# An attention and expert layer on one core: the output projection as three two-part products

### What is the reference?

```python
x = hidden_states                                   # (8, 512, 128)
# attention
h = layernorm(x)
q, k, v = (split_heads(h @ W) for W in (Wq, Wk, Wv))
scores = einsum('bhqd,bhkd->bhqk', q, k) + relative_bias
attn = softmax(scores, axis=-1)
ctx = einsum('bhqk,bhkd->bhqd', attn, v)            # joined to (8, 512, 1024)
x = x + ctx @ Wo                                    # Wo (1024, 128)
# experts
h = layernorm(x)
logits = -sum((h - keys) ** 2) + h @ rw.T + rb
topv, topi = top_k(logits, 4); w = softmax(topv)
hidden = gelu(h @ w1[e].T + b1[e])
x = x + sum over the 4 chosen e of w_e * (hidden @ w2[e].T + b2[e])
```

### What does the change do?

The output weights are loaded into a stretch of the shared buffer (`wo_stage`) and split once into `wo_hi` and `wo_lo`, the context of every pair into `ctxt_hi` (ScalarE) and `ctxt_lo` (VectorE, from a second copy of the context in SBUF that ScalarE makes; in the last two pairs from the bank itself). The projection becomes three products of 128 x 128 x 512 with the weights as the fixed operand. Its result is the transpose of the old one: after the eighth pair ScalarE copies it to SBUF (`copy_out`) and TensorE turns it back in four transposes (`turn_out`). VectorE's subtraction stands behind the third maximum of a step. The auxiliary bank moves from 4 to 3, the queries from 1 to 4, the last turned tile of a step from 4 to 1, and queries are projected ahead of the values. In the tail, the last element's routing begins one block later. The kernel is also built with `dynamic_dma_scratch_size=8192`.

```diff
             return divmod(b * NPR + i - k, NPR)
-        aside_bank, far_bank = banks[4], banks[5]
-        values_bank, queries_bank, keys_bank = banks[5], banks[1], banks[2]
+        aside_bank, far_bank = banks[3], banks[5]
+        values_bank, queries_bank, keys_bank = banks[5], banks[4], banks[2]
...
         def first_bank(v, hh):
-            return (banks[4], banks[7], banks[6], banks[3])[2 * v + hh]
+            return (banks[1], banks[7], banks[6], banks[3])[2 * v + hh]
         def weights_bank(b, i, v, hh):
-            return ps_t[hh] if (b, i) == (LAST, NPR - 1) else banks[1 + 2 * (v - 2) + hh]
+            if (b, i) == (LAST, NPR - 1):
+                return ps_t[hh]
+            if (v, hh) == (3, 1):
+                return banks[4] if (b, i) == (LAST, NPR - 2) else banks[1]
+            return banks[1 + 2 * (v - 2) + hh]
...
             drain()
-        TAIL_PE = {6: 0, 7: 1, 9: 2}
-        TAIL_ACT = {6: 0, 8: 1}
-        TAIL_DVE = {5: (3,), 7: (4, 5, 6), 8: (7, 8, 9), 9: (10, 11, 13, 14), 10: (15, 16)}
-        TAIL_POOL = {1: ("rstd",), 3: ("copy",)}
-        TAIL_POOL.update({8 + q: (q,) for q in range(SCATTERS)})
-        TAIL_POOL[8] = ("weights",) + TAIL_POOL[8]
-        TOTALS = 11
-        TAIL_PLAN_PE = {13: 0, 16: 1, 19: 2, 22: 3}
-        TAIL_PLAN_DVE = {14: 0, 17: 1, 18: 2, 20: 3, 21: 4, 23: 5}
+        TAIL_PE = {7: 0, 8: 1, 10: 2}
+        TAIL_ACT = {7: 0, 9: 1}
+        TAIL_DVE = {LEAD: (0, 1, 2), 6: (3,), 8: (4, 5, 6), 9: (7, 8, 9), 10: (10, 11, 13, 14), 11: (15, 16)}
+        TAIL_POOL = {2: ("rstd",), 4: ("copy",)}
+        TAIL_POOL.update({9 + q: (q,) for q in range(SCATTERS)})
+        TAIL_POOL[9] = ("weights",) + TAIL_POOL[9]
+        TOTALS = 12
+        TAIL_PLAN_PE = {14: 0, 16: 1, 19: 2, 22: 3}
+        TAIL_PLAN_DVE = {15: 0, 17: 1, 18: 2, 20: 3, 21: 4, 23: 5}
         PADS = 20
...
             sp.dma_start(hist[:, 0, :], region).then_inc(ld_r, 16)
             load_strips(2)
-            sp.dma_start(wo_sb[:], wo.rearrange("(n p) d -> p n d", p=P)).then_inc(ld_wo, 16)
+            sp.dma_start(wo_stage, wo.rearrange("(n p) d -> p n d", p=P)).then_inc(ld_wo, 16)
             for g in range(3, len(STRIP_HEADS)):
...
                 act.wait_ge(c_rdy, b * NPR + i + 1)
-                act.activation(ctxt[:, ::-1], ps_a[:], ACT.Copy).then_inc(c_cp, 1)
+                act.activation(ctxt_hi[:, ::-1], ps_a[:], ACT.Copy).then_inc(chi_rdy, 1)
+                if b * NPR + i < NB * NPR - 2:
+                    act.activation(ctxt[:, ::-1], ps_a[:], ACT.Copy).then_inc(c_cp, 1)
+
+            def copy_out(b):
+
+                act.wait_ge(o_rdy, b + 1)
+                act.activation(xt[:], ps_o[:], ACT.Copy).then_inc(out_cp, 1)
...
                     weights_t(*one, 3, 0)
                     weights_t(*one, 3, 1)
+                if i == 1 and exists(b - 1):
+                    copy_out(b - 1)
                 exps(b, i, 2, 0)
+                if (b, i) == (0, 1):
+                    act.wait_ge(ld_wo, 16)
+                    act.activation(wo_hi[:], wo_stage, ACT.Copy).then_inc(wo_hi_rdy, 1)
                 if goes_on(up[0]):
+                    queries_hi(*up, queries_bank)
                     values(*up, values_bank)
-                    queries_hi(*up, queries_bank)
                     keys_hi(*up, keys_bank)
...
                 expert_hi(3, 3)
                 gelu(2, 2)
+                copy_out(LAST)
...
                 return b * NPR + i > 1
+            def context_lo(b, i):
+
+                n = b * NPR + i
+                dve.wait_ge(chi_rdy, n + 1)
+                if n < NB * NPR - 2:
+                    dve.wait_ge(c_cp, n + 1)
+                dve.nop(nofuse=True)
+                whole_c = ctxt if n < NB * NPR - 2 else ps_a
+                backwards = slice(None) if n < NB * NPR - 2 else slice(None, None, -1)
+                dve.tensor_tensor(ctxt_lo[:, backwards], whole_c[:, :], ctxt_hi[:, backwards].bitcast(F32), ALU.subtract)\
+                    .then_inc(clo_rdy, 1)
+
             def residual(b):
-                dve.wait_ge(o_rdy, b + 1)
+                dve.wait_ge(out_rdy, b + 1)
                 dve.tensor_tensor(x_all[:, bass.ds(b * TC, TC), :], ps_o[:].rearrange("p (c d) -> p c d", c=TC),
...
                     weights_lo(2, OTHERS, 6)
                 if (b, i) == (0, 1):
+                    dve.wait_ge(wo_hi_rdy, 1)
+                    dve.tensor_tensor(wo_lo[:], wo_stage, wo_hi[:].bitcast(F32), ALU.subtract).then_inc(wo_rdy, 1)
                     routing_constants(0)
...
                     expert_lo(m, j)
                 if isinstance(m, int):
+                    if m == LEAD:
+                        residual(LAST)
                     for stage_no in TAIL_DVE.get(m, ()):
...
             def step(b, i):
-                up = pair_after(b, i, 1)
+                two, up = before(b, i, 2), pair_after(b, i, 1)
                 scores(b, i, 0, 0)
                 scores(b, i, 0, 1)
                 scores(b, i, 1, 0)
+                if exists(two[0]):
+                    context_lo(*two)
                 scores(b, i, 1, 1)
...
                 turned_lo(0, 0)
                 expert_lo(0, 0)
+                context_lo(LAST, NPR - 2)
                 turned_lo(1, 1)
...
                 finish(0, 0)
                 turned_lo(3, 3)
+                context_lo(LAST, NPR - 1)
                 expert_lo(3, 3)
-                residual(LAST)
                 finish(1, 1)
-                for stage_no in range(3):
-                    route_dve(dve, LAST, stage_no)
...
                     pe.wait_ge(klo_rdy, n + 1)
                     pe.wait_ge(qlo_rdy, n + 1)
+                    if n == 1:
+                        pe.wait_ge(tr_rdy, 1)
+                    if n >= 2:
+                        pe.wait_ge(pt_cp, 4 * (n - 1))
                 elif v == 1:
                     if n == 1:
                         pe.wait_ge(tr_rdy, 4)
-                    if n >= 2:
-                        pe.wait_ge(pt_cp, 4 * (n - 1))
+                    if n:
+                        aside_taken(*before(b, i, 1))
                 elif v == 2:
                     if n:
                         pe.wait_ge(v_cp, n + 1)
-                        aside_taken(*before(b, i, 1))
                 else:
...
                 n = b * NPR + i
                 pe.wait_ge(norm_rdy, TILES * n + 2 * v + hh + 1)
-                if n < NB * NPR - 1:
+                if (v, hh) == (3, 1) and n < NB * NPR - 2:
+                    pe.wait_ge(pt_cp, 4 * n + 1)
+                elif n < NB * NPR - 1:
                     pe.wait_ge(neg_rdy, TILES * (n + 1) + 2 * (v - 2) + hh + 2)
...
                 for hh in range(2):
                     pe.wait_ge(norm_rdy, 2 * v + hh + 1)
-                    if (v, hh) == (0, 0):
-                        pe.wait_ge(neg_rdy, 5)
                     if (v, hh) == (1, 0):
...
             def project_out(b, i):
-                pe.wait_ge(c_cp, b * NPR + i + 1)
+                pe.wait_ge(clo_rdy, b * NPR + i + 1)
                 if i == 0 and exists(b - 1):
                     pe.wait_ge(res_rdy, b)
-                for c in range(TC):
-                    mm = pe.matmul(ps_o[:, c * D:(c + 1) * D], ctxt[:, c * P:(c + 1) * P], wo_sb[:, i, :],
-                                   start=(i == 0 and c == 0), stop=(i == NPR - 1), skip_group_check=True)
+                for m, (w, context) in enumerate(((wo_lo, ctxt_hi), (wo_hi, ctxt_lo), (wo_hi, ctxt_hi))):
+                    mm = pe.matmul(ps_o[:], w[:, i, :], context[:], start=(i == 0 and m == 0), stop=(i == NPR - 1 and m == 2))
                 if i == NPR - 1:
                     mm.then_inc(o_rdy, 1)
+
+            def turn_out(b):
+
+                pe.wait_ge(out_cp, b + 1)
+                for c in range(TC):
+                    mm = pe.transpose(ps_o[:, c * D:(c + 1) * D], xt[:, c * P:(c + 1) * P], idn[:])
+                mm.then_inc(out_rdy, 1)
...
                     pe.wait_ge(pt_cp, 4 * (b * NPR + i))
                     route_pe(pe, b - 1, ROUTE_PE[i])
+                if i == 1 and exists(b - 1):
+                    turn_out(b - 1)
                 if i == NPR - 2 and b < LAST:
...
             def block_pe(m, j):
                 turn(m, j)
+                if isinstance(m, int) and m == LEAD:
+                    turn_out(LAST)
                 if isinstance(m, int) and m in TAIL_PE:
...
                     pe.wait_ge(w_lo_rdy, 6)
                 if n == 2:
-                    pe.wait_ge(ld_wo, 16)
+                    pe.wait_ge(wo_rdy, 1)
                 if exists(two[0]):
...
                     if up[0] > b:
                         pe.wait_ge(xlo_rdy, up[0] + 1)
+                    pe.wait_ge(neg_rdy, TILES * n + 5)
+                    project_q(up[1], queries_bank)
                     pe.wait_ge(neg_rdy, TILES * n + 6)
                     project_v(up[1], values_bank)
-                    if exists(one[0]):
```

(17 more changed lines are left out.)

### What did one profiled run look like?

How to read it: one execution, slowest core, us unless ns; L and a number is a source line. 1 busy time by engine, 2 the same in 40 slices (tenths; PEclk the granted TensorE clock), 3 DMA queues, 4 the chain that set the end, 5 groups by cost and what they waited for, 6 DMA issues and landing times.

```text
span 1070.2 us, 26938 instructions
## 1 busy us (share of the span) xinstructions
PE 1035.4 (97%) x8339; PEld 843.3 (79%) x8340; DVE 839.6 (78%) x2610; ACT 827.7 (77%) x2039; POOL 685.0 (64%) x900
## 2 busy tenths in 40 slices
PE   8999999999999999999999999999899999999991
PEld 4677777777777777777777777777679999999991
DVE  6888889888878888888888889889747665466794
ACT  5888888887888888888888888788867666867760
POOL 4654555774777577567757756774766777666662
PEclk8999999999999999999999999999999999999996
DMA  7577666766776677567757766687832532222555
GB/s 230 146 197 210 176 195 171 217 187 169 205 211 183 174 229 201 161 187 229 199 161 212 215 174 180 190 262 238 291 99 70 164 88 84 81 76 80 187 159 156
DMA packets 135208, 188.51 MB, mean 176 GB/s; under 512 B 18615, under 2 KB 108480, under 8 KB 135072
## 3 DMA queue, kind: packets, MB, share of 16 engines
q1 hardware_dynamic: 126368, 169.91, 55.4%
q0 software_dynamic: 8704, 16.93, 4.6%
HBM read 100.45 MB, written 87.36 MB: 175 GB/s over the span
## 4 chain that ended last, share of the span: by engine, by line
PE 84%; DVE 5%; DMA 5%; issue 2%; POOL 2%; ACT 1%; SPq 1%; POOLq 0%; DVEq 0%; ACTq 0%
PE bank L1571 15%; PE bank L1753 12%; PE bank L1640 10%; PE bank L1624 10%; PE bank L1585 9%; PE bank L1651 4%; PE bank L1522 4%; PE bank L1524 4%; PE bank L1523 4%; PE bank L1737 3%; PE bank L1739 3%; PE bank L1738 3%; DMA pt_d<-pt_dram 2%; DVE shared L1247 2%; PE bank L1709 1%
## 5 line engine op out<-in xcount | busy, mean ns | idle before, releaser
L988 POOL TENSOR_SCALAR shared<-shared,rinv 128x512 f32<-128x512 f32 x512 | 352.6, 700 | 244.0 <-DVE rinv L1253 242.1
L1062 ACT ACTIVATE shared<-shared,nmax 128x512 f32<-128x512 f32 x512 | 368.5, 733 | 73.6 <-DVE nmax L1247 73.6
L1247 DVE CUSTOM_DVE_ANT_0 shared<-bank,shared 128x512 f32<-128x512 f32 x512 | 330.1, 682 | 85.6 <-PE bank L1585 32.3
L1029 POOL DMA_INDIRECT y_dram<-yb,home x144 | 157.4, 1093 | 74.0 <-issue 52.8
L1269 DVE STREAM_TRANSPOSE turned<-shared 128x512 f32<-128x512 f32 x248 | 160.8, 687 | 0.0
L1068 ACT ACTIVATE pt_e<-bank 128x512 f32<-128x512 f32 x256 | 145.0, 595 | 19.6 <-PE bank L1585 19.5
L401 POOL DMA_INDIRECT xs_dram<-copies,slot x128 | 134.4, 1050 | 39.0 <-issue 25.7
L1753 PE MATMUL bank<-shared,act_h 128*128 x1152 | 140.6, 275 | 0.4 <-ACT act_h L1119 0.3
L1585 PE MATMUL bank<-idn,shared 128*128 128x128 f32 x1024 | 137.0, 276 | 0.9 <-DVE nmax L1247 0.5
L1753 PEld LDWEIGHTS bank<-shared,act_h 128*128 128x128 f32 x1152 | 134.6, 192 | 1.1 <-issue 1.0
L1585 PEld LDWEIGHTS bank<-idn,shared 128*128 128x128 f32 x1024 | 112.8, 141 | 24.6 <-issue 15.2
(11 more groups left out here) (229 smaller groups left out, 1867.4 us busy)
## 6 DMA issues: line engine op xcount, KB each, us to landing
pt_dram<-turned SPq DMA_DIRECT2D x496, 128.0 KB, 2.4
pt_d<-pt_dram SPq DMA_DIRECT2D x124, 512.0 KB, 4.4
xb<-xs_dram SPq DMA_DIRECT2D x64, 130.0 KB, 2.1
shared<-in_experts SPq DMA_DIRECT2D x16, 514.0 KB
yk_sb<-y_dram SPq DMA_DIRECT2D x32, 256.0 KB, 5.9
shared<-roll_dram SPq DMA_DIRECT2D x3, 768.0 KB, 8.2
y_dram<-yb,home POOLq DMA_INDIRECT x144, 2.5
xs_dram<-pad_sb SPq DMA_DIRECT2D x17, 130.0 KB, 2.0
```

Of the source, the lines that this page charges most:

```text
L988: pool.tensor_scalar(tile, tile, rinv[:, 2 * v + hh:2 * v + hh + 1], 1.0, ALU.mult, ALU.mult)\
L1029: pool.indirect_dma_start(y_dram, bass.IndirectOffsetOnAxis(ap=home[:, j, c:c + 1], axis=0), yb[:, j, c, :], None, bounds_check=last_row, ...
L1062: act.activation(prob[:, v, hh, :], prob[:, v, hh, :], ACT.Exp, bias=nmax[:, n:n + 1], scale=-1.0, accum_out=rsum[:, n:n + 1]).then_inc(ex ...
L1247: dve.tensor_tensor_reduce(prob[:, v, hh, :], score_bank(v, hh)[:], strips[:, 2 * i + hh, v * P:v * P + S], -1.0, BIG, ALU.add, ALU.min, n ...
```

### What were the times without the change?

| | |
|---|---|
| time, median of 3 runs | 1072.03 us (1070.18 to 1073.03) |
| profiled execution, its own time | 1072.16 us |
| profiled execution, span | 1070.2 us |
| mean granted TensorE clock | 0.987 |
| TensorE (PE) busy | 1035.4 us, 97% |
| VectorE (DVE) busy | 839.6 us, 78% |
| ScalarE (ACT) busy | 827.7 us, 77% |
| GpSimd (POOL) busy | 685.0 us, 64% |
| chain that ended last, share on TensorE | 84% |
| output projection (L1651), TensorE busy | 67.6 us |

### What did the forecast say?

TensorE was taken to bound attention. From 1072.0 us, a net 4.7 us came off TensorE, 1 us was given back for VectorE and 1 us added for splitting weights: 1069.3 us, range 1065 to 1075.

### Did it help?

The kernel now needs 1.3% more time.

The changed kernel takes 1084.67 us (median of 7 runs, 1082.65 to 1086.39) against 1070.28 us before (8 runs): 1.3% slower, ratio 1.013, 95% interval 1.0117 to 1.0143.

A forecast was written before the change was run, and what follows sets the result against it.

The forecast's parts named there:

- The subtraction's price: VectorE, behind the third maximum of a step: a subtraction of some 0.6 us into 0.51 us idle, 1 us given back in all.
- TensorE's section: TensorE, third block's weight turn to value projection: 2.49 us instead of 2.64 us, 0.15 us shorter.
- the changes of form: TensorE, switches between float32 and two-part products around the new projection: without the two, the gain would be about 13 us.
- Times 64: Attention on TensorE: the section's 0.15 us saving counted for all 64 head pairs, 9.6 us.
- the TensorE sum: TensorE in attention: 9.6 us saved, 4.9 us added by turning results back, net 4.7 us shorter.
- Turning the result back: TensorE, four transposes for each batch element: 0.61 us each time, eight times 4.9 us.
- Splitting the output weights: ScalarE and VectorE while the pipeline fills: about 1 us, once.
- The other side: Routing steps: late VectorE maxima and the earlier-asked auxiliary bank stop TensorE, 0.4 us in 20 steps, 1077 us; chance slower 0.16.

### Why was the prediction wrong?

The prediction was 1069.3 us, and the kernel took 1084.67 us, against 1070.28 us before. Two causes account for the loss of 14 us: VectorE and GpSimd hold each other up at the new subtraction (9.6 us less without the hold-up), and GpSimd's last token scatter, one block later, stops TensorE (6.4 us less with it put back). With both undone at once the kernel took 1071.51 us against 1072.13 us before, so together they are the whole loss; one by one they add up to a little more than it, with a scatter of some 2 us on each figure and a small overlap at block 32. Neither was in the sum.

**The subtraction's price (the step that failed).** The prediction priced VectorE's new subtraction at 0.6 us, like the other low parts, set it into 0.51 us of idle time, and gave back 1 us in all for it. But the other low parts read one operand from a bank; this one reads both from SBUF, and then VectorE and GpSimd's normalising go one after the other. A subtraction begun 0.01 us after a GpSimd operation of 0.68 us took 1.22 us; where VectorE came first it took 0.69 us and the GpSimd operation 1.24 us. In the traces the last step of attention starts 5.3 us later than before, and 6.7 us earlier again without the hold-up. Over the run the subtraction took 0.68 to 1.35 us (median 0.86 us), and GpSimd's normalising grew from 352.6 to 365.0 us. With the same subtraction reading one operand from a bank it took 0.68 to 0.69 us each of 64 times, GpSimd's sum went back to 352.6 us, and the kernel took 1075.08 us, 9.6 us less. With the subtraction left out it took 1075.26 us: unhindered, it costs nothing that can be told from the scatter; the hold-up costs it all. The Trainium skill has this in SBUF — State Buffer, section SBUF: two separate sides: a VectorE operation with two SBUF inputs and a GpSimd operation that reads SBUF share a pair of ports under an exclusive lock, so that the one that starts first keeps it and the other blocks. The trace agrees in the two rows just told: the one that began 0.01 us earlier keeps its time and the other takes about the sum. It does not agree everywhere: five subtractions began 0.10 us ahead of a GpSimd operation, which kept its 0.70 us, and took 1.35 us themselves.

**GpSimd's queue in the expert blocks (left out of the sum).** The change also moves the last element's routing one expert block later. The prediction had no term for that. In a block with a token scatter GpSimd issues three indirect transfers, 1.29 us apart, 3.87 us, where TensorE takes 3.43 us; so its queue falls behind TensorE, and before the change its last scatter came only just too late: TensorE waited 0.6 us for the tokens of block 32. That wait, one row of TensorE's waits before the change, was the sign that nothing was to spare. One block later, the scatter came 3.4 us later, TensorE stood still 4.3 us, and its granted clock fell from 1.00 to 0.50, that is from 2.4 to 1.2 GHz, for about 6 us: block 32 took 6.24 us instead of 3.47 us. Together 6.4 us. With the routing put back one block and nothing else, the kernel took 1078.24 us, 6.4 us less. The Trainium skill, in TensorE: Matmul & The Clock Gate, Part 1: The HAM clock gate, lists the two states, 1.2 GHz when TensorE is idle and 2.4 GHz when it is busy. The trace agrees: a granted clock of 0.50 from 909.5 to 912.5 us and of 1.00 from 915.7 us.

**TensorE's section.** For the stretch from the turn of the third block's weights to the next projection the forecast was 2.49 us instead of 2.64 us, by counting the changes between float32 and two-part products; measured 2.44 us, and a step without routing fell from 11.51 to 11.27 us. The size held, but one term was misread: 0.31 us for the change back to float32 came from rows at the end of the scores, where it is 0.32 us after the change too (303.09 to 303.41 us). Behind the new products the same change took 0.23 us (304.83 to 305.06 us), no more than between two products. The turn ahead of them took 0.85 us instead of the 0.81 us assumed. The remark that the gain would be about 13 us without the changes of form compares 0.69 with 0.90 us alone; by the terms of the sum (twice 0.81 and three times 0.23 us) it would be 21 us.

**Times 64.** The gain was taken for every head pair. Of the eight steps of an element, it came in steps 0 and 2, in part in step 5, and in step 1 under the turning back. In steps 3, 4 and 6, in which routing or the next element's tokens are laid between the matmuls, TensorE next waits for VectorE's work on them, and VectorE, which works without a pause from the turned tile on, did not get faster: even with the subtraction left out these steps took 13.27, 12.06 and 12.18 us, against 13.31, 12.08 and 12.12 us before. Step 7 took 12.17 us against 11.96 us: there TensorE waited 0.2 to 0.9 us for the transfer that brings the turned weights back, in five of six elements. Before the change TensorE had hardly a gap in these steps, but little to spare behind it: 0.13 us for VectorE's `mask` in step 4 of each element was the one sign of it. So with both causes undone the kernel took 1071.51 us against 1072.13 us, ratio 0.9993, and not the 0.4% less that the TensorE sum alone promised.

**Turning the result back.** Turning the result back to its old layout was forecast at 0.61 us for each element; with the subtraction left out, step 1 is 11.86 us against 11.27 us for step 2, 0.59 us. Held.

**Splitting the output weights.** Splitting them was forecast at 1 us, once; step 2 of the first element took 13.33 us instead of 11.50 us, 1.8 us, with a wait of 1.3 us for a maximum in it. Right in kind, short by 0.8 us.

**The other side.** For a slower outcome the prediction named VectorE with late maxima and the auxiliary bank, asked for one score tile earlier, stopping TensorE. VectorE was late, though by the hold-up and not by 0.6 us more work. The bank did not stop TensorE: with all the old banks the kernel took 1090.28 us, 5.6 us more than changed. The price, 0.4 us in 20 steps or 1077 us, was too low, and the range of 1065 to 1075 us left out both causes.

### What carries over to other kernels?

Price an instruction by where its operands lie and by who else is at work then: a VectorE operation with both operands in SBUF, set beside GpSimd work, is not the operation of the same size with an operand in a bank. A copy that is made to free a bank earlier has this price (whether the true subtraction from the context's own bank would be faster here was not tried, as it would hold that bank longer). A short wait for a queue that falls behind at each block is a deadline that is already missed: price any shift in what feeds that queue, and with it the low clock that follows an idle TensorE. And a busy TensorE without gaps can still have a second engine just as full behind it: multiply a saving only by the steps in which nothing else ends at the same moment.

### What did the runs show of the hardware?

- VectorE's subtraction of 128x512 float32 with two SBUF operands: 0.69 us alone, up to 1.35 us beside GpSimd's normalising; with one operand from a bank never over 0.692 us. Where the two began 0.01 us apart, the earlier kept its time in both rows shown, so a small shift of either engine changes which is late: the same step took 13.27 or 13.7 us. First come was not the whole rule: in step 6 of five elements a subtraction (one at 470.75 us) begun 0.10 us ahead of a GpSimd operation that kept its 0.70 us, and at the end of a GpSimd transfer, took 1.35 us. What decided there wasn't tried.
- After 4.3 us of idle time TensorE's granted clock was 0.50 for 3.0 us and 0.52 for the next 3.2 us, which made block 32 2.8 us longer (6.24 instead of 3.47 us). An idle time of 0.6 us at the same place left the clock at 1.00.
- On TensorE at full clock the first two-part product of 512 columns behind a float32 group starts its successor 0.33 us later, the following ones 0.23 us, and the float32 group behind the last of them also starts 0.23 us after it.
